# A chunk's closing moved between stages, split projections, and seeds with a constant bias

**Trace summary.** One profiled execution on the slowest core, in us unless ns is written; L12 is line 12 of the kernel. 1 busy time (PEld: TensorE's weight loads), 2 busy tenths in 40 slices (PEclk: granted clock), 3 DMA queues, 4 the chain that ended last, 5 costly groups with the idle time before them and its releaser, 6 DMA issues. The chain is left out here.

```text
span 4727.2 us, 104596 instructions
## 1 busy us (share of the span) xinstructions
PE 3947.8 (84%) x42500; PEld 2604.9 (55%) x42500; DVE 3517.3 (74%) x5963; ACT 3400.7 (72%) x4130; POOL 359.6 (8%) x559
## 2 busy tenths in 40 slices
PE   7932229888988996996599999999999999999977
PEld 4422229888888983442255555555555555555543
DVE  2255559999999994221688888888888888888834
ACT  1133349888888981111399999999999999999942
POOL 0000000000000000002002111121211112120100
PEclk9955559999999998998699999999999999999989
DMA  2289995555545444545335444353444434444223
GB/s 67 85 271 344 341 321 186 172 174 173 179 162 179 162 141 138 147 151 150 100 93 137 101 117 112 97 138 96 132 99 125 108 95 134 99 132 99 60 94 133
DMA packets 399291, 690.91 MB, mean 146 GB/s; under 512 B 79784, under 2 KB 272488, under 8 KB 361832
## 3 DMA queue, kind: packets, MB, share of 16 engines
q1 hardware_dynamic: 339040, 608.86, 43.8%
q0 software_dynamic: 16512, 58.73, 4.0%
q10 hardware_dynamic: 43280, 16.92, 1.3%
HBM read 532.82 MB, written 151.59 MB: 145 GB/s over the span
## 5 line engine op out<-in xcount | busy, mean ns | idle before, releaser
L1183 DVE CUSTOM_DVE_ANT_0 m_junk<-m_rough,m_rows 128x1024 bf16<-128x1024 f32 x1024 | 1253.1, 1224 | 250.1 <-PE m_rough L1050 178.2
L1132 ACT ACTIVATE m_scores<-m_strip,k_minus_big 128x1024 f32<-128x1024 fp8e4 x1024 | 1145.0, 1118 | 106.1 <-POOL m_strip L981 41.0
L677 PE MATMUL g_acc<-g_vals,g_pos 128*128 128x130 f16 x8192 | 979.9, 221 | 125.3 <-DVE g_neg L582 125.3
L544 ACT ACTIVATE g_step<-g_arow,k_steep 128x512 fp8e4<-128x512 f32 x1536 | 951.3, 709 | 137.3 <-DVE g_pos L575 132.3
L1146 ACT ACTIVATE m_whole<-m_scores 128x1024 int32<-128x1024 f32 x1024 | 1030.2, 1006 | 22.1 <-PE m_scores L1083 22.1
L677 PE MATMUL g_acc<-g_vals,g_neg 128*128 128x130 f16 x8192 | 979.7, 223 | 0.0
L1064 PE MATMUL m_acc<-m_v,m_halves 128*128 128x129 f16 (+1 forms) x16384 | 896.8, 208 | 85.4 <-ACT m_got L1109 85.4
L1064 PEld LDWEIGHTS m_acc<-m_v,m_halves 128*128 128x128 f16 x16384 | 750.7, 98 | 320.2 <-issue 284.7
L677 PEld LDWEIGHTS g_acc<-g_vals,g_pos 128*128 128x128 fp8e4 x8192 | 812.0, 99 | 141.6 <-DVE g_neg L582 101.5
L1208 DVE TENSOR_SCALAR m_halves<-m_whole 128x2048 f16<-128x2048 uint16 x1024 | 711.4, 695 | 127.0 <-ACT m_whole L1146 125.6
L677 PEld LDWEIGHTS g_acc<-g_vals,g_neg 128*128 128x128 fp8e4 x8192 | 795.9, 97 | 0.0
(11 more groups left out here) (146 smaller groups left out, 2990.8 us busy)
## 6 DMA issues: line engine op xcount, KB each, us to landing
g_vals<-scr_gat_v SPq DMA_DIRECT2D x128, 1040.0 KB, 5.3
m_v<-scr_v SPq DMA_DIRECT2D x64, 1032.0 KB, 7.9
b_stage<-in_adj SPq DMA_DIRECT2D x64, 1024.0 KB, 9.3
m_kA<-scr_k_hi SPq DMA_DIRECT2D x128, 512.0 KB, 6.2
scr_row_mask<-b_rowm SPq DMA_DIRECT2D x64, 512.0 KB, 8.8
m_kB<-scr_k_lo SPq DMA_DIRECT2D x64, 512.0 KB, 5.5
m_rows<-scr_row_mask POOLq DMA_DIRECT2D x64, 512.0 KB, 6.4
scr_gat_v<-b_tab SPq DMA_DIRECT2D x32, 520.0 KB, 10.1
```

What stands on the lines that cost most here:

```text
L544: ins = nc.scalar.activation(step[:, n % RING, t, :], arow[:, b, :], ACT.Sigmoid, scale=STEEP, bias=k.steep[:, h, 4 * j + t:4 * j + t + 1] ...
L677: mm = pe.matmul(acc[:, b, it, lo:hi], edges[:, n % RING, t, rows], vals[:, b, 4 * j + t, lo:hi], start=j == 0 and t == 0 and lo == 0, sto ...
L1132: nc.scalar.activation(scores[:, n % 2], strip[:, 2 * st:2 * st + 2, :].rearrange("p t i -> p (t i)"), ACT.Identity, bias=k.minus_big[:, 0 ...
L1183: nc.vector.tensor_tensor_reduce(out=junk[:, n % 2], in0=rough[:].rearrange("p a m -> p (a m)"), in1=rows[:, n % TC, n // TC * WIDE:(n // ...
```

**Timings so far.**

| what | value |
|---|---|
| median time (3 runs) | 4722.33 us (4721.46 to 4722.55) |
| the profiled execution | 4729.1 us, span 4727.2 us |
| span 1300 to 1420 us (`gat`): busy PE, DVE, ACT | 106.26, 118.78, 102.32 of 120 us |
| `gat`: last unit taken out, then its closing | from 1785.33 us, closing 1787.99 to 1801.80 us |
| `project_heads`: first and last start of a projection product | 1830.0 and 2207.4 us |
| span 2900 to 3400 us (`attend`): busy PE, DVE, ACT | 479.37, 439.41, 485.58 of 500 us |
| `attend`: starts of the four f16 score products of a step, 512 columns each | 3004.28, 3004.49, 3004.71, 3004.93 us |

**Reference program.**

```python
# layer 0: masked additive attention, 8 heads of 64
a = softmax(leaky_relu(awh_i[:, None] + awh_j[None]) + (1 - adj) * -1e10, axis=1)
x = layernorm(x + einsum('ijh,jhf->ihf', a, wh))
# layer 1: masked dot-product attention, 8 heads of 64
q, k, v = (einsum('nd,hdk->hnk', x, W) for W in (Wqs, Wks, Wvs))
scores = q @ k^T / 8 + 0.01 * eye - 1e16 * (1 - max(adj, eye))
x = layernorm(x + einsum('hqm,hmk,hko->qo', softmax(scores), v, Wo))
```

**Change tried.** In `gat`, only the division's numerators go to memory, and the sums stay on the chip in `k.den`; the closing is dropped there.

```diff
-                link(nc.vector.tensor_tensor(num[:, :, h, :], part[:, :, 0, 0:F], part[:, :, 1, 0:F], ALU.add))
-                link(nc.vector.tensor_tensor(den[:, :, h:h + 1], part[:, :, 0, F:F + 1], part[:, :, 1, F:F + 1], ALU.add))
-            def end_chunk(c):
-            def divide(c):
-            def alone(c):
-            def residual(c):
-            def norm_chunk(c):
...
+                if h == 0 and c >= 2:
+                    dve.wait_ge(num_out[c % 2], 16 * (c // 2))
+                link(nc.vector.tensor_tensor(num[:, c % 2, :, h, :], part[:, :, 0, 0:F], part[:, :, 1, 0:F], ALU.add))
+                if h == H - 1:
+                    dve.sem_inc(num_ready, 1)
+                nc.vector.tensor_tensor(k.den[:, c * TC:(c + 1) * TC, h:h + 1], part[:, :, 0, F:F + 1], part[:, :, 1, F:F + 1], ALU.add)
...
+                pool.dma_start(y_v[:, c * TC:(c + 1) * TC, :], num[:, c % 2].rearrange("p t h f -> p t (h f)")).then_inc(num_out[c % 2], 16)
```

```diff
+            def prepare(c, part):
+                if part == 0:
+                    ... lone, rden (4 small operations) ...
+                    dve.wait_ge(y_in[b], 32 * (c // 2 + 1))
+                    link(nc.vector.tensor_tensor(y[:], nums[:, b], rden[:] broadcast, ALU.mult))
+                if part == 1:
+                    for t in range(TC): y2[:, t, :] = lone * k.mean_wh
+                if part == 2:
+                    link(nc.vector.tensor_tensor(y[:], y[:], y2[:], ALU.add))
+                if part == 3:
+                    nc.vector.tensor_tensor(y[:], y[:], xs[:, b], ALU.add).then_inc(summed, 1)
+                if part == 4:
+                    for t in range(TC): nc.vector.bn_stats(bn[:, t, :], y[:, t, :])
+                if part == 5:
+                    for t in range(TC): nc.vector.bn_aggr(mv[:, t, :], bn[:, t, :])
+                    nc.vector.tensor_scalar(tmp[:], mv[:, :, 1], EPS, None, ALU.add).then_inc(var_ready, 1)
+                if part == 6:
+                    ... rstd from ScalarE's root (5 small operations) ...
+                if part == 7:
+                    for t in range(TC): x1[:, b, t, :] = (y - mean) * rstd, .then_inc(normed, 1)
...
+            for c in range(C):
+                for g in range(GROUPS):
+                    lower(c, g)
+                    if c + 1 < C:
+                        if g < 8:
+                            prepare(c + 1, g)
+                        if g == 9 or g == 10:
+                            lower_x(c + 1, 2 * (g - 9))
+                            lower_x(c + 1, 2 * (g - 9) + 1)
...
+                if GROUPS * c + g >= 4:
+                    pe.wait_ge(low, GROUPS * c + g - 3)
+                for kb in range(KB):
+                    for at, (wx, xx) in enumerate(((wh, xTh), (wl, xTh), (wh, xTl))):
+                        mm = pe.matmul(ps[:, g % 4, :], wx[...], xx[...], start=first, stop=last)
...
+            for c in range(C):
+                for g in range(GROUPS):
+                    group(c, g)
+                    if c + 1 < C and (g == 9 or g == 10):
+                        turn(c + 1, 2 * (g - 9))
+                        turn(c + 1, 2 * (g - 9) + 1)
```

In `attend`, the seed's bias is a constant of the instruction and no longer a tile of one column:

```diff
-                nc.scalar.activation(scores[:, n % 2], strip[...], ACT.Identity,
-                                     bias=k.minus_big[:, 0:1], scale=BIG / EDGE).then_inc(seeded, 1)
+                nc.scalar.activation(scores[:, n % 2], strip[...], ACT.Copy,
+                                     bias=-BIG, scale=BIG / EDGE).then_inc(seeded, 1)
```

More of the change, by code:

```diff
@@ L56 @@
 EDGE = 2.0 ** -6
+WSCALE = 2.0 ** 6
 SLOPE = 0.2
@@ L439, in _, with gat @@
                     mm.then_inc(t_done, 1)
-def gat(nc, k, x, scr):
+def gat(nc, k, scr):
     QUADS = NT // 4
@@ L461, in gat @@
         part = s.sb("part", [P, TC, 2, F + 1], F32)
[L462 to L470, removed]
+        num = s.sb("num", [P, 2, TC, H, F], F32)
         acc = s.ps("acc", [P, 2, TC, 512], F32)
@@ L683, in _, with project_heads @@
             for c in range(C):
[L684 to L690, removed]
+                pool.wait_ge(num_ready, c + 1)
+                pool.dma_start(y_v[:, c * TC:(c + 1) * TC, :], num[:, c % 2].rearrange("p t h f -> p t (h f)")).then_inc(num_out[c % 2], 16)
+            for b in range(2):
+                pool.wait_ge(num_out[b], 16 * C // 2)
+def project_heads(nc, k, x, Wks, Wqs, Wvs, scr):
+    GROUPS = 2 * KB + TC
     with ExitStack() as ctx:
         s = Space(nc, ctx, "p")
[L694 to L698, removed]
-        x1 = s.sb("x1", [P, 2, TC, D], F32)
[L700 to L703, removed]
+        w = s.sb("w", [P, 3, KB, H, F], F32)
+        wh = s.sb("wh", [P, 3, KB, H, F], F16)
+        wl = s.sb("wl", [P, 3, KB, H, F], F16)
+        nums = s.sb("nums", [P, 2, TC, D], F32)
+        xs = s.sb("xs", [P, 2, TC, D], F32)
+        y = s.sb("y", [P, TC, D], F32)
+        y2 = s.sb("y2", [P, TC, D], F32)
+        x1 = s.sb("x1", [P, 2, TC, D], F32)
+        xTh = s.sb("xTh", [P, 2, KB, CW], F16)
+        xTl = s.sb("xTl", [P, 2, KB, CW], F16)
+        lone = s.sb("lone", [P, TC, H], F32)
+        rden = s.sb("rden", [P, TC, H], F32)
+        bn = s.sb("bn", [P, TC, 6], F32)
+        mv = s.sb("mv", [P, TC, 2], F32)
+        root = s.sb("root", [P, TC], F32)
+        rstd = s.sb("rstd", [P, TC], F32)
+        tmp = s.sb("tmp", [P, TC], F32)
         hi = s.sb("hi", [P, 4, CW], F16)
@@ L708, in project_heads @@
         ps = s.ps("ps", [P, 4, CW], F32)
-        w_in, y_in = s.sem("w_in"), [s.sem("y_in0"), s.sem("y_in1")]
-        chain, rooted, normed, t_done, t_copied = s.sem("chain"), s.sem("rooted"), s.sem("normed"), s.sem("t_done"), s.sem("t_copied")
-        done, high, low, ones_in, passed = (s.sem(n) for n in ("done", "high", "low", "ones_in", "passed"))
+        w_in = [s.sem(f"w_in{n}") for n in range(3)]
+        y_in = [s.sem("y_in0"), s.sem("y_in1")]
+        w_high, w_low, ones_in, summed = (s.sem(n) for n in ("w_high", "w_low", "ones_in", "summed"))
+        chain, var_ready, rooted, normed = s.sem("chain"), s.sem("var_ready"), s.sem("rooted"), s.sem("normed")
+        t_done, t_high, t_low = s.sem("t_done"), s.sem("t_high"), s.sem("t_low")
+        done, high, low, passed = (s.sem(n) for n in ("done", "high", "low", "passed"))
         out = [s.sem(f"out{b}") for b in range(4)]
@@ L716, in project_heads, with load, store_x1 @@
         y_v = scr.y.rearrange("(n p) d -> p n d", p=P)
+        x_v = x.rearrange("(n p) d -> p n d", p=P)
         x1_v = scr.x1.rearrange("(n p) d -> p n d", p=P)
-        GROUPS = 2 * KB + TC
         @block.sync
         def _(sp):
[L722 to L729, removed]
+            def load(c):
+                tiles = slice(c * TC, (c + 1) * TC)
+                sp.dma_start(nums[:, c % 2], y_v[:, tiles, :]).then_inc(y_in[c % 2], 16)
+                sp.dma_start(xs[:, c % 2], x_v[:, tiles, :]).then_inc(y_in[c % 2], 16)
+            def store_x1(c):
                 sp.wait_ge(normed, TC * (c + 1))
                 gate(sp, passed)
-                sp.dma_start(x1_v[:, ds(c * TC, TC), :], x1[:, b]).then_inc(x_out[b], 16)
-                if more:
-                    sp.dma_start(ys[:, b], y_v[:, ds((c + 2) * TC, TC), :]).then_inc(y_in[b], 16)
+                sp.dma_start(x1_v[:, c * TC:(c + 1) * TC, :], x1[:, c % 2]).then_inc(x_out[c % 2], 16)
+            load(0)
+            for n, src in enumerate((Wqs, Wks, Wvs)):
+                for kb in range(KB):
+                    sp.dma_start(w[:, n, kb], src[:, kb * P:(kb + 1) * P, :].rearrange("h p f -> p h f")).then_inc(w_in[n], 16)
+            load(1)
+            store_x1(0)
+            for c in range(C):
+                if c + 2 < C:
+                    sp.wait_ge(summed, c + 1)
+                    gate(sp, passed)
+                    load(c + 2)
                 for g in range(2 * KB):
-                    sp.wait_ge(low, 4 + GROUPS * c + g + 1)
+                    sp.wait_ge(low, GROUPS * c + g + 1)
                     gate(sp, passed)
@@ L747, in chunk @@
-                sp.wait_ge(low, 4 + GROUPS * (c + 1))
-                gate(sp, passed)
-                for twice in range(2):
-                    sp.dma_start(scr.v[:, :, ds(c * TC + twice * NT, TC), :].rearrange("h p t v -> p h (t v)"),
-                                 vv[:, b].rearrange("p h t v -> p h (t v)")).then_inc(v_out[b], 16)
-            with sp.Fori(0, C // 2 - 1) as i:
-                for b in range(2):
-                    chunk(i, b, True)
+                        sp.dma_start(scr.q_hi[rows, c * CW:(c + 1) * CW], hi[:, g % 4, :]).then_inc(out[g % 4], 16)
@@ new lines, in _ @@
+                        sp.dma_start(scr.q_lo[rows, c * CW:(c + 1) * CW], lo[:, g % 4, :]).then_inc(out[g % 4], 16)
+                    else:
+                        for at in (c * CW, c * CW + N):
+                            sp.dma_start(scr.k_hi[rows, at:at + CW], hi[:, g % 4, :]).then_inc(out[g % 4], 16)
```

(212 more changed lines are left out.)

99 lines of the change are left out of this document (4 added, 95 removed).

**Forecast.** Each stage was taken as bound by another engine: VectorE in the first attention, TensorE in the projections, ScalarE in the second attention. Gains of 85 + 100 + 85 = 270 us take 4722 to 4450 us, range 4395 to 4535.

**Effect.** New time over old: 0.9425, so faster.

The changed kernel takes 4451.26 us (median of 4 runs, 4445.76 to 4457.00) against 4722.44 us before: ratio 0.9425, 95% interval 0.9408 to 0.9441, 271 us less. The profiled execution took 4445.76 us with a span of 4444.0 us.

What follows compares the result with a forecast made beforehand.

Steps and rivals of the forecast that it cites:

- its three terms: Gains forecast for the three stages: first attention 85 us, projections 100 us, second attention 85 us; sum 270 us.
- Closing out of the first attention: First attention, VectorE busy 118.78 of 120 us: seven closings of 13.4 us leave the loop, 93 us, taken as 85.
- Prologue: Eighth closing moves from the first attention's tail into the next stage's prologue, replacing loads, preparation and weight splitting there: 0.
- Projections: TensorE's groups go from 3.43 to 2.6 us, a chunk from some 48 to about 35 us: 100 us gained.
- Second attention: ScalarE's seed saves up to 112 ns in 1024 steps, 115 us; 85 taken, as VectorE and TensorE leave little room.
- The feared case: Projections: VectorE falls out of step with TensorE, chunk 62 us, neither attention gains: 4835 us; slower given 0.02.

**Why the prediction was right.**

The main cause, in one line: each of three stages lost work on the engine that set its pace there (the first attention 99.8 us on VectorE, the projections 107.0 on TensorE, the second attention 64.7 on ScalarE), and the kernel went from 4722.4 to 4451.3 us, 271 us less; 4450 was forecast, with a range of 4395 to 4535. The mechanism was right in all three stages. That the sum came out within 2 us is luck: its three terms were 15 and 7 us too low and 20 too high, and two stretches that it put at nothing or left out changed by 2.5 us more and 6.2 less.

- **Closing out of the first attention: 85 forecast, 99.8 measured.** VectorE was busy 99% there, and a unit (one chunk by one head) with a closing took 29.1 us, one without 15.5. After the move such a unit takes 15.6 to 15.7. The prediction had counted 93 us for seven closings and taken 8 off in case another engine would bind; none did: TensorE and ScalarE rose to 97 and 96% busy, close below VectorE's 99, and still did not take the lead. Seven closings gave 94 us; most of the other 6 came from 0.09 us in each of the other units, a wait on the unit's last sum, which the prediction had not seen. The closing's length, 13.4 us, was right, though the parts that the prediction names for it, three passes of 2.29 us, eight of 0.68 and 1.5 of small work, add up to 13.8: consecutive instructions overlap a little.
- **The closing's new place: cheap.** With it left out of the projections, the stretch from first to last product fell by only some 4.5 us (270.4 to 265.9) and the prologue by 7.3. What cost 94 us on a busy VectorE cost about 5 us for seven chunks on one that had been idle 74% of the time (94 of 360 us busy).
- **Prologue, from the first attention's last eviction to the first projection product: 0 forecast, 2.5 us more measured.** The last closing left the tail of the first attention for this place, and splitting the weights and rows put 11 us in (47.2 us with f16 products, 35.9 with f32). The way from the last projection product to the first score product, which the prediction left out, became 6.2 us shorter (111.1 to 104.9); why was not traced.
- **Projections: 100 forecast, 107.0 measured.** A group of products fell from 3.43 to 2.59 us, as forecast from the spacing of f16 products. With the products put back in f32, and closing and turning left between the groups, the stretch was 343.3 us: 73 us belong to the products and 34 to the rest, in the main to TensorE no longer standing between chunks, where it had waited 24.6 us. A chunk is 34.2 us on average (239.5 us for seven, from first product to first product); 35 were forecast, with 3.5 us for 16 transposes, which take 1.7. Twelve groups and the transposes alone are 32.8 us. The first chunk misses that by 2.4 us, with a granted clock of 0.54 in its first 5.3 us; two take 36.0 and 35.7, where ScalarE waits over 9 us for a store of q before it may overwrite the buffer, and VectorE, behind it with lowering and closing, then keeps TensorE waiting 2.6 and 2.3 us.
- **Second attention: 85 forecast, 64.7 measured.** The term that was sized too high. The seed is ScalarE's pass that sets a step's scores from the mask, and the exp its second pass over them. The prediction took a seed as short as the exp, 112 ns less, as the bound, 115 us, and 85 as what the busy other engines would leave. The seed fell by 90 ns (1118 to 1028); 1024 times 90 ns is 92 us. Of these, 16 us go to TensorE: with the eight small identity products of a unit left out, the stretch fell by another 16.3 us, from 2155.2 to 2138.9. Some 6 us go to the exp, which is 1012 ns in the kernel without those products and was 1006 before. The rest, some 5 us, was not traced. The seed alone, put into the kernel before, took it from 4722.8 to 4657.5 us with the same 2155.0 us stretch.
- The feared case, that VectorE with closing, splitting and lowering would fall out of step in the projections and a chunk would grow to 62 us, did not come: VectorE was busy 180 of 260 us, 25.9 in a chunk (28 were forecast), and TensorE 250.

The Trainium skill, "ScalarE: Activation LUTs", section "What ACT_TABLE_LOAD costs", says that each operand given as a pointer to one value per partition adds about 93 ns to an ACTIVATE with immediates. The trace agrees: 90 ns on the seed, whose function changed from Identity to Copy in the same edit. An estimate from that figure, times 1024 steps, is 95 us, too high for the reasons given above.

**What to carry to other kernels.**

Work on an engine that is 99% busy cost its full length here, 94 us; the same work on that engine in a stage where it was busy a quarter of the time cost some 5 us. There it was cut into eight pieces, one after each group, with four buffers between TensorE and VectorE; what one long piece or fewer buffers would have cost was not run. A bias that is the same everywhere belongs in the instruction, not in a tile: 90 ns of 1118 here. When the leading engine has a small margin over the next one in the mean, look for the steps in which the next one has extra work: of the 27 us that the second attention fell short of 92, 16 were lost there.

**What the runs showed of the hardware that was not expected.**

Before, TensorE's clock also fell during a closing. Busy time by stretch around one closing in the kernel before (stretch, us, then busy us and instructions of TensorE, its weight loads, VectorE, ScalarE and GpSimd, granted clock, DMA share, GB/s):

```profile
1110.00:1155.00 45.00, 37.92 (x578) 37.04 (x576) 44.47 (x79) 33.58 (x55) 0.75 (x1) 0.85 0.50 175
```

The same times in the changed kernel:

```profile
1110.00:1155.00 45.00, 43.79 (x752) 43.26 (x750) 44.69 (x85) 43.33 (x71) 0.00 (x0) 1.00 0.48 156
```

The granted clock has the levels 1.2 and 2.4 GHz, shown as 0.50 and 1.00; 0.85 is a mean of both. In steps of 4 us it is 1.00 up to 1112 us and 0.50 from 1116 to 1128. From 1104 to 1120 us TensorE was busy 7.1 of 16 us, with stops of up to 3.57 us in which it waited for VectorE's masks while VectorE closed the chunk. After the move the clock is 1.00 from 700 to 1670 us. The lower clock cost next to nothing, since VectorE set the pace: the closing unit was 13.6 us longer than the others, and the closing itself is 13.4 us of VectorE.
